# Splitting attention's row maxima on VectorE instead of GpSimd

## What was changed

The split moves from GpSimd to VectorE with the same four operations, and in the list from turn 0 of stage k - 1 to turn 4 of stage k - 2, where it stands right behind the last maximum of group k and ahead of the turn's other tasks. The parts buffer gets its axes in the order (half, head, part, tile).

```diff
     for k in range(K):
-        place("split", k, k - 1, 0)
+        place("split", k, k - 2, 4)
...
-        mx_parts = sb("mx_parts", [P, 2, G, 3, QT], BF16)
-        mx_rest = sb("mx_rest", [P, G, QT])
+        mx_parts = sb("mx_parts", [P, 2, 2, GP, 3, QT], BF16)
+        mx_rest = sb("mx_rest", [P, 2, GP, QT])
...
-                pool.wait_ge(s1_free, (k + 1) * S1N)
-                if k >= 2:
-                    wait_full(pool, f"maxT{k - 2}")
-                m = mx[:, par].rearrange("p a j t -> p (a j) t")
-                high, mid, low = (mx_parts[:, par, :, c, :] for c in range(3))
-                nc.gpsimd.tensor_copy(high, m).then_inc(max_step, 1)
-                pool.wait_ge(max_step, 3 * k + 1)
-                nc.gpsimd.tensor_tensor(mx_rest[:, :, :], m, high, ALU.subtract).then_inc(max_step, 1)
-                pool.wait_ge(max_step, 3 * k + 2)
-                nc.gpsimd.tensor_copy(mid, mx_rest[:, :, :]).then_inc(max_step, 1)
-                pool.wait_ge(max_step, 3 * k + 3)
-                nc.gpsimd.tensor_tensor(low, mx_rest[:, :, :], mid, ALU.subtract).then_inc(max_split, 1)
...
+                dve.wait_ge(s1_free, (k + 1) * S1N)
+                if k >= 2:
+                    wait_full(dve, f"maxT{k - 2}")
+                m = mx[:, par]
+                high, mid, low = (mx_parts[:, par, :, :, c] for c in range(3))
+                nc.vector.tensor_copy(high, m).then_inc(max_step, 1)
+                dve.wait_ge(max_step, 3 * k + 1)
+                nc.vector.tensor_tensor(mx_rest[:, :, :, :], m, high, ALU.subtract).then_inc(max_step, 1)
+                dve.wait_ge(max_step, 3 * k + 2)
+                nc.vector.tensor_copy(mid, mx_rest[:, :, :, :]).then_inc(max_step, 1)
+                dve.wait_ge(max_step, 3 * k + 3)
+                nc.vector.tensor_tensor(low, mx_rest[:, :, :, :], mid, ALU.subtract).then_inc(max_split, 1)
```

More of the change, by code:

```diff
@@ L564, in mask_probs @@
                                                 pattern=[[0, G], [1, P]], channel_multiplier=-1).then_inc(masked, 1)
-            def split_maxima(k):
-                par = k % 2
-                pool.wait_ge(s1_free, (k + 1) * S1N)
-                if k >= 2:
-                    wait_full(pool, f"maxT{k - 2}")
-                m = mx[:, par].rearrange("p a j t -> p (a j) t")
-                high, mid, low = (mx_parts[:, par, :, c, :] for c in range(3))
-                nc.gpsimd.tensor_copy(high, m).then_inc(max_step, 1)
-                pool.wait_ge(max_step, 3 * k + 1)
-                nc.gpsimd.tensor_tensor(mx_rest[:, :, :], m, high, ALU.subtract).then_inc(max_step, 1)
-                pool.wait_ge(max_step, 3 * k + 2)
-                nc.gpsimd.tensor_copy(mid, mx_rest[:, :, :]).then_inc(max_step, 1)
-                pool.wait_ge(max_step, 3 * k + 3)
-                nc.gpsimd.tensor_tensor(low, mx_rest[:, :, :], mid, ALU.subtract).then_inc(max_split, 1)
             def add_x(b):
@@ L597, in _ @@
                         fill_keys(arg)
-                    elif kind == "split":
-                        split_maxima(arg)
                     elif kind == "prefix":
@@ L914, in turn_max @@
                 pe.wait_ge(max_split, k + 1)
-                nc.tensor.transpose(max_bank(m), mx_parts[:, k % 2].rearrange("p h c t -> p (h c t)"), identb[:, :])\
+                nc.tensor.transpose(max_bank(m), mx_parts[:, k % 2].rearrange("p a j c t -> p (a j c t)"), identb[:, :])\
                     .then_inc(full(f"maxT{k}"), 1)
@@ L1185, in row_maxima, with split_maxima @@
                 nc.vector.tensor_reduce(mx[:, k % 2, half, :, qt], scores, AX.X, ALU.max).then_inc(s1_free, 1)
+            def split_maxima(k):
+                par = k % 2
+                dve.wait_ge(s1_free, (k + 1) * S1N)
[10 more added lines that the diff above has]
+                nc.vector.tensor_tensor(low, mx_rest[:, :, :, :], mid, ALU.subtract).then_inc(max_split, 1)
             def normalise(k):
@@ L1251, in part @@
                     row_maxima(*arg)
+                elif kind == "split":
+                    split_maxima(arg)
                 elif kind == "number":
```

## The program it belongs to

```python
xn = _layernorm(x, axis=-1)
s = attention(xn, qk_w, qk_b, v_w, cproj_w, gains)
g = _silu(moe(xn, gate_w, w1, w2))
x = x + s * g

# attention:
scores = jnp.einsum('bhqd,bhkd->bhqk', q, k) / jnp.sqrt(jnp.float32(hd))
scores = jnp.where(causal, scores, neg)
attn = jax.nn.softmax(scores, axis=-1)
new_attn = resid_gain * attn + skip_gain * eye - centre_gain * uniform
out = jnp.einsum('bhqk,bhkd->bhqd', new_attn, v) ... @ cproj_w

# moe: top-1 routing with a capacity of 160 tokens an expert
h = jax.nn.relu(jnp.einsum('ecd,edh->ech', dispatch, w1))
expert_out = jnp.einsum('ech,ehd->ecd', h, w2)
ans = jnp.einsum('tec,ecd->td', combine_weights, expert_out)
```

## Baseline

| | |
|---|---|
| median of 3 runs | 260.63 us (257.94 to 264.95) |
| profiled execution, its own time | 260.84 us |
| its span | 259.1 us, 4834 instructions |
| TensorE busy | 213.3 us (82%) |
| VectorE busy | 175.5 us (68%) |
| ScalarE busy | 135.9 us (52%) |
| GpSimd busy | 123.2 us (48%) |
| chain that ended last | PE 48%, POOL 18%, issue 12%, DVE 12%, ACT 8% |

### Its profile

One profiled execution on the slowest core, in us unless ns is written; L12 is line 12 of the kernel. 1 busy time (PEld: TensorE's weight loads), 2 busy tenths in 40 slices (PEclk: granted clock), 3 DMA queues, 4 the chain that ended last, 5 costly groups with the idle time before them and its releaser, 6 DMA issues.

```text
span 259.1 us, 4834 instructions
## 1 busy us (share of the span) xinstructions
PE 213.3 (82%) x1664; PEld 112.6 (43%) x1664; DVE 175.5 (68%) x517; ACT 135.9 (52%) x276; POOL 123.2 (48%) x217
## 2 busy tenths in 40 slices
PE   5875697587997998999898998999899697958860
PEld 1453222133654645475546554656543242324530
DVE  5976974647565587759776768587889969705254
ACT  4564000367573666754655575547666665636740
POOL 7041377758094616732353134222727888742314
PEclk9999957979999999999999999999999999879998
DMA  6769211119630504269314122490010111100005
GB/s 184 226 167 274 59 55 47 51 58 255 140 85 1 162 4 121 84 160 268 78 30 150 56 84 83 111 243 17 4 44 24 41 32 33 31 10 0 4 0 162
DMA packets 29257, 23.58 MB, mean 91 GB/s; under 512 B 3201, under 2 KB 26130, under 8 KB 29202
## 3 DMA queue, kind: packets, MB, share of 16 engines
q1 hardware_dynamic: 28176, 21.20, 31.5%
q0 software_dynamic: 1024, 2.07, 2.7%
q10 hardware_dynamic: 34, 0.01, 0.0%
HBM read 13.40 MB, written 4.72 MB: 70 GB/s over the span
## 4 chain that ended last, share of the span: by engine, by line
PE 48%; POOL 18%; issue 12%; DVE 12%; ACT 8%; DMA 1%; POOLq 0%; DVEq 0%; ACTq 0%
PE o_bank L888 10%; PE s_bank L861 7%; PE mi_bank L941 7%; PE mi_bank L931 6%; POOL xn L530 4%; POOL slot_rows L522 4%; ACT probs L685 4%; POOL probs L563 4%; PE mi_bank L750 3%; PE s_bank L824 3%; DVE s_bank L1181 2%; PE mi_bank L779 2%; PE s_bank L838 2%; DMA x_sb<-in_L_attn_x 1%; DVE rest L1064 1%
## 5 line engine op out<-in xcount | busy, mean ns | idle before, releaser
L685 ACT ACTIVATE probs<-s_bank 128x512 f32<-128x512 f32 x160 | 87.1, 599 | 52.1 <-PE s_bank L861 49.5
L1181 DVE CUSTOM_DVE_ANT_0 s_bank<-s_bank,causal 128x384 f32<-128x384 f32 (+1 forms) x128 | 78.0, 645 | 32.3 <-PE s_bank L824 29.5
L563 POOL TENSOR_SCALAR_AFFINE_SELECT probs<-probs 128x512 f32<-128x512 f32 x64 | 40.7, 649 | 88.5 <-ACT probs L685 88.3
L824 PE MATMUL s_bank<-stack 64*128 64x512 bf16 (+3 forms) x256 | 55.6, 312 | 5.1 <-DVE mx L1181 4.5
L861 PE MATMUL s_bank<-stack 64*128 64x128 bf16 (+3 forms) x256 | 48.1, 306 | 3.2 <-ACT probs L685 2.4
L888 PE MATMUL o_bank<-probs,v_aug 128*9 128x256 f32 (+3 forms) x512 | 42.2, 451 | 0.0
L1185 DVE TENSOR_REDUCE mx<-s_bank 128x2 f32<-128x512 f32 (+1 forms) x64 | 32.7, 553 | 0.7 <-PE s_bank L838 0.5
L861 PEld LDWEIGHTS s_bank<-stack 64*128 64x128 bf16 x256 | 14.8, 95 | 32.0 <-ACT probs L685 20.6
L824 PEld LDWEIGHTS s_bank<-stack 64*128 64x128 bf16 x256 | 20.0, 95 | 18.1 <-DVE mx L1181 10.6
L931 PE MATMUL mi_bank<-slot_xT,w_sb 128*128 128x160 f32 x128 | 22.8, 312 | 5.0 <-DVE onorm L1198 3.6
L941 PE MATMUL mi_bank<-hid,w_sb 128*128 128x160 f32 x128 | 21.2, 308 | 3.1 <-DVE rest L1064 2.4
(11 more groups left out here) (135 smaller groups left out, 254.3 us busy)
## 6 DMA issues: line engine op xcount, KB each, us to landing
w_sb<-in_L_ffn_w SPq DMA_DIRECT2D x32, 256.0 KB, 3.2
stack<-parts SPq DMA_DIRECT2D x24, 256.0 KB, 4.8
slot_sb<-slot_rows SPq DMA_DIRECT2D x5, 256.0 KB, 3.8
result_rows<-slot_sb SPq DMA_DIRECT2D x5, 256.0 KB, 2.8
x_sb<-in_L_attn_x SPq DMA_DIRECT2D x4, 256.0 KB, 4.4
stack<-mx_rows SPq DMA_DIRECT2D x64, 3.0 KB
out<-w_sb SPq DMA_DIRECT2D x3, 256.0 KB, 2.3
slot_rows<-in_L_attn_x SPq DMA_DIRECT2D x1, 256.0 KB, 6.4
```

The source lines that it names most:

```text
L563: nc.gpsimd.affine_select(out=v, in_=v, compare_op=ALU.is_ge, fill=0.0, base=0, pattern=[[0, G], [1, P]], channel_multiplier=-1).then_inc( ...
L685: nc.scalar.activation(probs[:, k % 2, S2_ITEMS[at], :], s2_bank[n % S2_BANKS][:, :], ACT.Exp, scale=SCALE).then_inc(s2_free, 1)
L824: mm = nc.tensor.matmul(pt[:, j * w:(j + 1) * w] if len(blocks) > 1 else pt[:, 0:w], stack[rows, b, g * GP + j, 0, qt * P:(qt + 1) * P], s ...
L1181: nc.vector.tensor_tensor_reduce(bank, bank, causal[:, S - w:S], 1.0, NEG, ALU.add, ALU.max, mx[:, k % 2, half, j, qt:qt + 1]).then_inc(s1 ...
```

## A guess before measuring

The prediction took TensorE, busy 82% of the span, to bound the kernel. From 260.6 us it took 9.5 us of removed waits and added 4.5 us for VectorE's operations: 255.6 us, range 250.5 to 260.5 us.

## On the chip

The kernel now needs 4.2% more time.

The kernel after took 271.42 us (268.06 to 273.04 in ten runs), the kernel before 263.15 us (257.94 to 268.35) over the ten runs now made of it. The ratio is 1.0415, with a 95% interval of 1.0353 to 1.0477; it is taken over fast runs alone, without those that ran over 1.5% above the fastest of the same kernel, so it isn't the quotient of the two medians. The profiled execution took 271.26 us.

The account below looks back on a forecast made before the run.

Parts of the forecast that it names:

- TensorE waited 12.4 us for GpSimd's split: Transposes of the split maxima on TensorE: 12.4 us of waits in six places for GpSimd's last split operation, to be removed.
- An unheld operation follows the last one every 0.20 to 0.21 us: VectorE: four dependent small operations at this spacing, about 0.85 us for each group, 13.5 us over 16.
- The normalisation was named as what would pay for it: Added operations stand ahead of the heads' normalisation, which releases a PSUM bank; TensorE already waited 3.6 us in four places.
- The way to the other side: VectorE's 0.85 us lands in full on TensorE in 14 full stages, 12 us, against 9.5 us back: 263 us.
- the sum: Whole kernel: 260.6 - 9.5 + 4.5 = 255.6 us.
- The gain term: TensorE's removed waits for the split: 4 us at the start plus 5.5 us from middle and gather stretch, about 9.5 us.
- the cost term: VectorE ahead of the normalisation: one stage in two pays 0.6 of 0.85 us, later maxima a little late; 4.5 us.

## Afterwards

### Why the prediction was wrong

**The main cause.** The forecast was 255.6 us, faster; the kernel took 271.42 us, 4.15% more than before. At its new place the split on VectorE runs into GpSimd's masks, fills and indirect DMAs, and its casts and subtractions are held until GpSimd's running instruction ends: a cast of 16 elements took up to 2.67 us instead of 0.17 us. All this stands ahead of the normalisation that releases a PSUM bank to the experts' matmuls, so TensorE's waits for it rose from 3.6 to 12.3 us, and at the end of the longest of them its granted clock fell to half. With four operations of the same size, at the same place and behind the same waits, but in a form that GpSimd doesn't hold (reductions of one source over one element, the remainders set to zero, so that only the time is comparable), the kernel took 253.03 us, a ratio of 0.969 to before in place of 1.042. So the holds cost 0.072 of 261.9 us, about 19 us.

**What was right.** TensorE waited 12.4 us for GpSimd's split, and the change was to take this away: it did, and no such wait was left. An unheld operation follows the last one every 0.20 to 0.21 us: so it is, and an unheld split takes 0.8 us, against the 0.85 us that were forecast. The normalisation was named as what would pay for it. The way to the other side that was named, all of the split's unheld time landing on TensorE, gave 263 us and was to cost 12 us. The unheld split measured 7 us (below), so what the sum lacked was of another kind.

**The gain term was too small.** It was put at 9.5 us, less than the waits removed. With the split left out altogether the kernel took 246.06 us, a ratio of 0.9416, 15.8 us under the 261.9 us of before. The waits alone don't price it. In that kernel the granted clock up to 60 us is 0.94 against 0.89 before, and GpSimd is busy 109.7 us against 123.2 us; how the rest of the gain divides wasn't separated.

**The step that failed is the cost term.** It took 0.85 us a group from two undisturbed operations at 28 us and charged 4.5 us. Measured against the kernel with no split, the split on VectorE at this place costs 1.0415 - 0.9416 = 0.0999, about 26 us. Of these the four operations themselves, unheld, are 0.9692 - 0.9416 = 0.0276, 7 us against the 4.5 us of the forecast, so this part was under-sized too. The remaining 19 us were not in the sum at all: that GpSimd could hold VectorE's operations was put at nothing. The profile of before had the warning. There the small operation of the normalisation took 0.17 to 0.19 us in nine of its sixteen instances and 0.32 to 0.58 us in the other seven, and each of these seven ended 0.02 to 0.03 us behind a mask of GpSimd. One of them (timeline, kernel before):

```profile
141.25 0.63 POOL L563 TENSOR_SCALAR_AFFINE_SELECT probs<-probs 128x512 f32<-128x512 f32 x1 [0.79 <-ACT probs L685]
141.42 0.49 DVE L1195 TENSOR_TENSOR recg<-rec,gains 128x16 f32<-128x16 f32 x1
```

The mask ends at 141.88 us, the operation at 141.91 us. The fills stand in that trace too, just where the split was to go: GpSimd filled from 72.72 to 76.26 us, and the normalisation, ahead of which the split was to be put, began at 74.04 us.

**What amplified it.** In the profiled executions TensorE was busy 221.4 us after the change, 213.3 us before it and 210.2 us with the unheld operations, for the same matmuls. Of the 20.5 us between the spans of the kernel after and of the unheld one (269.5 and 249.0 us), 11.2 us are this longer busy time and 9.3 us idle time of TensorE. The Trainium skill, page "TensorE: Matmul & The Clock Gate", section "What's actually happening", says that TensorE falls back to its lower clock when it has been idle and needs sustained work to leave it. The trace of the kernel after agrees: a granted clock of 0.50 from 72 to 78 us, after a wait of 2.94 us that ended at 72.36 us, with TensorE busy all the time from 74 us on.

**Place or engine?** Neither alone. With GpSimd still splitting at the new place the ratio was 0.978; with VectorE splitting at the old place, behind the normalisation and a few maxima later, it was 0.9645 (252.03 us). With the split on VectorE at the end of the same turn it was 0.982, and with the split as in the kernel after but GpSimd's three long fills moved out of the way 1.0185. So the fills are about 6 of the 19 us. The rest goes with the short holds, for the larger part by masks, which the kernel meets in nearly every stage: in four of the sixteen groups a mask began only 0.05 or 0.06 us before the first cast.

**What stays open.** In the two kernels that split later on VectorE, the normalisation went first and fewer operations were held (17.6 and 18.8 us of split instead of 26.75 us). How their gain divides between the two wasn't separated. Nor was it shown how some 14 us of holds become 19 us of the kernel's time; the clock's part in it is read from the traces, and no run changed it alone.

### What to carry to other kernels

Before small casts or two-input operations in SBUF move to VectorE, look at what GpSimd runs at that moment: a held operation shows no wait, only a duration far over that of its fellows, which ends with GpSimd's. Price it by the length of GpSimd's instruction, not by its own 0.17 us, and look at what stands behind it. A cast put as a reduction over one element wasn't held (169 to 172 ns throughout); for the subtractions, which need two inputs, no such form was tried here. A place behind the operation that others wait for kept the gain. And test engine and place one at a time: two changes that each gain may lose together.

### What was unexpected about the hardware

A held operation doesn't have to be the next to be served. By the starts in the profile, the cast that began at 68.14 us, in the fill of 66.80 to 68.60 us, was still held through the next fill, which GpSimd began at 68.54 us, after the cast. The Trainium skill, page "SBUF — State Buffer", section "Who interferes with whom", says that whoever issues first gets the ports; here the trace differs, since the second of two back-to-back fills, which overlap by 0.06 us in the profile, passed the waiting cast by. This is how a cast of 16 elements reached 2.24 us (and 2.67 us at 101.42 us), longer than either fill.

A fill doesn't hold an operation with two inputs in SBUF. In the kernel before, three ran at full speed inside fills, one of them at 88.83 us (0.18 us) in the middle of a fill of 87.82 to 89.62 us. Another (timeline):

```profile
72.72 1.80 POOL L499 MEMSET stack<- 128x2048 f32 x1
...
74.33 0.17 DVE L1195 TENSOR_TENSOR recg<-rec,gains 128x16 f32<-128x16 f32 x1
```

This agrees with that section, by which such an operation contends with instructions of GpSimd that read SBUF, and a fill only writes.
